# Flattening an attention stage: score and maximum tiles of three or four slots in one stretch, weighted sums in another

## What was changed

The loops over heads become straight code. A head is cut into ten groups of slots (3, 3, 3, 3, 4, twice). For a group, TensorE first does all scores of its slots with five to eight maximum tiles among and behind them, then all weighted sums of the group before. Four buffers of probabilities become seven; two query/key stacks become three, and a stack is loaded two heads ahead of its first exact use. The maxima of the next head but one begin in the last two groups of a head; 13 of head 1 are computed before head 0 begins. The two score buffers and the three shared banks stay. Operands of the elimination steps grow from 64 to 128 rows, the new rows zero.

```diff
-MAX_FROM, MAX_PER = 5, 3
-PREV_SLOT = 3
-LU_SLOTS = (4, 29)
+SHARED = 3
+STACKS = 3
+RING = 7
+GROUPS = (3, 3, 3, 3, 4) * NQB
+STARTS = tuple(sum(GROUPS[:p]) for p in range(len(GROUPS)))
+PHASES = len(GROUPS)
+LEAD = 2
+MAX_IN = (7, 6, 7, 5, 8, 7, 6, 5, 5, 8)
+LU_AT = {3: 0, 7: 1}
+OUT_AT = {1: 1, 6: 0}
+ROW_AT = PHASES - LEAD
...
-            def scores(n, u, s):
-
-                pe.wait_ge(exp_done, n * SLOTS + s - 1 + EXP_CREDIT)
+            def scores(n, s):
+                i, u = n * SLOTS + s, n % STACKS
+                if s == 0:
+                    pe.wait_ge(row_in[u], 32 * (n // STACKS + 1))
+                if i >= 2:
+                    pe.wait_ge(exp_done, i - 1)
...
+            def weighted(n, p):
+                for s in range(STARTS[p], STARTS[p] + GROUPS[p]):
+                    i, qb, m = n * SLOTS + s, s // KT, s % KT
+                    if s == 0:
+                        pe.wait_ge(v_ready, V_CLEARED + n + 1)
+                    if m == 0 and n + qb:
+                        pe.wait_ge(oT_ready, n * NQB + qb)
+                    pe.wait_ge(exp_done, i + 1)
+                    for x in range(2):
+                        last = pe.matmul(av[x * VW:(x + 1) * VW, :], vst[n % 2][:, m, :], pr[i % RING][:, x * 512:(x + 1) * 512],
+                                         start=(m == 0), stop=(m == KT - 1))
+                    last.then_inc(av_done, 1)
...
+            def group_scores(n, p):
+                items = agenda(n, p)
+                for x in range(GROUPS[p]):
+                    for _ in range(1 + (x > 1)):
+                        if items:
+                            through_bank(*items.pop(0))
+                    scores(n, STARTS[p] + x)
+                for item in items:
+                    through_bank(*item)
...
+            for item in opening():
+                through_bank(*item)
+            for n in range(NH):
+                for p in range(PHASES):
+                    group_scores(n, p)
+                    if n + p:
+                        weighted(*((n, p - 1) if p else (n - 1, PHASES - 1)))
```

More of the change, by code:

```diff
@@ L359, in _ @@
             ch.do(dve.tensor_copy(G[:, :], pB[0:RD, 0:RD]))
-            dve.tensor_copy(M[:, 0:RD], G[:, :])
-            dve.tensor_copy(M[:, ML:ML + RD], ident[0:RD, 0:RD])
+            dve.tensor_copy(M[0:RD, 0:RD], G[:, :])
+            dve.tensor_copy(M[0:RD, ML:ML + RD], ident[0:RD, 0:RD])
             dve.wait_ge(pt_mm, 1)
@@ L692, with first_max, agenda, opening @@
 NMAX = KT * (T // MAXW)
-MAX_FROM, MAX_PER = 5, 3
-PREV_SLOT = 3
-LU_SLOTS = (4, 29)
 SCALE = float(HD) ** -0.5
[L699 to L720, removed]
-SHARED = 3
-assert USES % SHARED == 0
+SHARED = 3
+STACKS = 3
[8 more added lines that the diff above has]
+ROW_AT = PHASES - LEAD
+assert sum(MAX_IN) == NMAX and sum(GROUPS) == SLOTS
+V_CLEARED = 4
+EARLY = sum(MAX_IN[ROW_AT:])
+def first_max(p):
+    return sum(MAX_IN[ROW_AT:p]) if p >= ROW_AT else EARLY + sum(MAX_IN[:p])
+def agenda(n, p):
+    h = n + 1 + (p >= ROW_AT)
+    items = [("max", h, first_max(p) + x) for x in range(MAX_IN[p])] if h < NH else []
+    if p in LU_AT:
+        items.append(("lu", n, LU_AT[p]))
+    if p in OUT_AT and n >= OUT_AT[p]:
+        items.append(("out", n - OUT_AT[p], OUT_AT[p]))
+    if p == ROW_AT and n + 1 < NH:
+        items.append(("row", n + 1, None))
+    return items
+def opening():
+    return ([("max", 0, x) for x in range(NMAX)] + [("max", 1, x) for x in range(SHARED)] + [("row", 0, None)]
+            + [("max", 1, x) for x in range(SHARED, EARLY)])
 SPLITS = NH // 2
@@ L743, in attention @@
         ident = g["ident"]
-        q = [sb(f"q_stack{u}", [P, T], F32R) for u in range(2)]
-        k = [sb(f"k_stack{u}", [P, T], F32R) for u in range(2)]
+        q = [sb(f"q_stack{u}", [P, T], F32R) for u in range(STACKS)]
+        k = [sb(f"k_stack{u}", [P, T], F32R) for u in range(STACKS)]
         vst = [sb(f"v_stat{u}", [P, KT, VW]) for u in range(2)]
-        pr = [sb(f"probs{i}", [P, QB]) for i in range(4)]
+        pr = [sb(f"probs{i}", [P, QB]) for i in range(RING)]
         mxp = sb("max_parts", [P, KT, T // MAXW])
@@ L758, in attention @@
         av = psum("av", [P, 512])
[L759 to L763, removed]
+        stack_in = [sem(f"stack_in{u}") for u in range(STACKS)]
+        row_in = [sem(f"row_in{u}") for u in range(STACKS)]
+        ones_ready, sc_done, exp_done, av_done = (sem(x) for x in ("ones_ready", "sc_done", "exp_done", "av_done"))
+        use_done, use_free, nm_ready, nmT_ready, oT_ready, v_ready, ob_ready, rc_done, chain = (
+            sem(x) for x in ("use_done", "use_free", "nm_ready", "nmT_ready", "oT_ready", "v_ready", "ob_ready", "rc_done", "chain"))
         out_st = [sem(f"out_st{u}") for u in range(2)]
@@ L778, in attention, with load_stacks @@
         lu_copied = sem("lu_copied")
-        BASE = NMAX
-        EXP_CREDIT, AV_CREDIT, USE_CREDIT, OT_CREDIT, OUT_CREDIT = 2, 4, SHARED, 1, 16
         block = ctx.enter_context(nc.Block())
-        def bank(j):
-            return shared[(BASE + j) % SHARED]
         @block.sync
         def _(sp):
-            def load_stacks(n, u):
-                r = bass.ds(n * HD, HD)
+            def load_stacks(n):
+                u, r = n % STACKS, slice(n * HD, (n + 1) * HD)
+                if n >= STACKS:
+                    sp.wait_ge(sc_done, (n - STACKS + 1) * SLOTS)
                 for dst, parts in ((q[u], ("q_hi", "q_hi", "q_lo")), (k[u], ("k_hi", "k_lo", "k_hi"))):
@@ L794, in load_stacks, with max_row @@
                         sp.dma_start(dst[i * HD:(i + 1) * HD, :].bitcast(F32), g[part][r, :]).then_inc(stack_in[u], 16)
-            def max_row(n, u):
+            def max_row(n):
+                u = n % STACKS
                 sp.wait_ge(nmT_ready, n + 1)
@@ L801, in max_row, with store @@
                                  nmT[part * KT:(part + 1) * KT, :].bitcast(F32)).then_inc(row_in[u], 16)
[L803 to L817, removed]
+            def store(n):
                 sp.wait_ge(ob_ready, (n + 1) * NQB)
-                dst = g["attn_scratch"][bass.ds((n // H) * T, T), bass.ds((n % H) * HD, HD)].rearrange("(t p) d -> p t d", p=P)
-                sp.dma_start(dst, ob[u][:, :, :]).then_inc(out_st[u], 16)
+                dst = g["attn_scratch"][(n // H) * T:(n // H + 1) * T, (n % H) * HD:(n % H + 1) * HD].rearrange("(t p) d -> p t d", p=P)
+                sp.dma_start(dst, ob[n % 2][:, :, :]).then_inc(out_st[n % 2], 16)
             def load_weights(i):
-                if not isinstance(i, int):
+                if i:
                     sp.wait_ge(wlo_ready, i)
@@ L838, in store_weights @@
                     at += n
-            load_next(0, 0)
+            sp.wait_ge(ones_ready, STACKS)
+            for n in range(STACKS):
+                load_stacks(n)
             load_weights(0)
[L842 to L852, removed]
+            max_row(0)
+            for n in range(NH):
+                if n:
+                    store(n - 1)
+                if n % 2:
+                    store_weights(n // 2)
+                    if n + 1 < NH:
+                        load_weights(n // 2 + 1)
+                if n + 1 < NH:
+                    max_row(n + 1)
+                if n + STACKS < NH:
+                    load_stacks(n + STACKS)
+            store(NH - 1)
             for u in range(2):
-                sp.wait_ge(out_st[u], 16 * NH // 2 + OUT_CREDIT)
-            sp.wait_ge(w_out, 96 * SPLITS + OUT_CREDIT)
+                sp.wait_ge(out_st[u], 16 * NH // 2)
+            sp.wait_ge(w_out, 96 * SPLITS)
         @block.gpsimd
@@ L860, in _ @@
             for u in range(2):
[L861 to L864, removed]
+                pool.memset(vst[u][:, :, :], 0.0).then_inc(v_ready, 1)
+                pool.wait_ge(v_ready, 2 * u + 1)
+                pool.memset(vst[u][:, :, HD:HD + 1], 1.0).then_inc(v_ready, 1)
+            pool.wait_ge(v_ready, V_CLEARED)
             pool.tensor_copy(vst[0][:, :, 0:HD], V[:, 0, :, :]).then_inc(v_ready, 1)
[L867 to L882, removed]
+            for n in range(NH):
+                if n + 1 < NH:
+                    if n:
+                        pool.wait_ge(av_done, n * SLOTS)
+                    pool.tensor_copy(vst[(n + 1) % 2][:, :, 0:HD], V[:, n + 1, :, :]).then_inc(v_ready, 1)
+                if n % 2 == 0:
+                    i = n // 2
+                    pool.wait_ge(w_in, 48 * i + 48)
+                    if i:
+                        pool.wait_ge(w_out, 96 * i)
+                    pool.tensor_copy(whi[:, :], wraw[:, :]).then_inc(whi_ready, 1)
+                    pool.wait_ge(whi_ready, i + 1)
+                    pool.tensor_tensor(wlo[:, :], wraw[:, :], whi[:, :].bitcast(F32), ALU.subtract).then_inc(wlo_ready, 1)
         @block.scalar
         def _(act):
-            act.sem_inc(exp_done, EXP_CREDIT)
-            act.sem_inc(oT_ready, OT_CREDIT)
             act.wait_ge(d_ready, 1)
@@ L892, in evacuate, with exps @@
```

(202 more changed lines are left out.)

22 lines of the change are left out of this document (9 added, 13 removed).

## The program it belongs to

```python
scores = jnp.einsum('bhnd,bhmd->bhnm', q, k) * HD ** (-0.5)
attn = jax.nn.softmax(scores, axis=-1)
out = jnp.einsum('bhnm,bhmd->bhnd', attn, v)
```

## The kernel as it stood

| | |
|---|---|
| median of 3 runs | 4464.11 us (4457.55 to 4473.41) |
| span of the profiled execution | 4459.1 us |
| PE (TensorE matmul) busy | 4197.3 us, 94% of the span |
| DVE (VectorE) busy | 2098.4 us, 47% |
| ACT (ScalarE) busy | 1412.1 us, 32% |
| first and last weighted-sum matmul start | 684.9 us, 3054.2 us |
| mean granted TensorE clock, 900 to 1600 us | 0.97 |
| the same, 840 to 860 us, inside one head | 1.00 |
| maximum matmuls L957, 900 to 3000 us | 1792, idle before them 84.3 us |

### One profiled run, no edit

How to read it: one execution, slowest core, us unless ns; L and a number is a source line. 1 busy time by engine, 2 the same in 40 slices (tenths; PEclk the granted TensorE clock), 3 DMA queues, 4 the chain that set the end, 5 groups by cost and what they waited for, 6 DMA issues and landing times. The chain is left out here.

```text
span 4459.1 us, 52938 instructions
## 1 busy us (share of the span) xinstructions
PE 4197.3 (94%) x16606; PEld 2301.2 (52%) x16606; DVE 2098.4 (47%) x4268; ACT 1412.1 (32%) x1588; POOL 108.2 (2%) x114
## 2 busy tenths in 40 slices
PE   6899989999999999999999999998978999999998
PEld 2566653434343434343434343444666777777775
DVE  4444456656575656565656565661551221212221
ACT  0111104444444444444444444443431111111111
POOL 0000000000000000000000000000000000000000
PEclk8899978999999999999999999998999999999998
DMA  4233311021202120212021202114556233333232
GB/s 151 77 106 106 101 64 42 20 58 39 58 19 58 39 58 19 58 39 58 19 58 39 58 19 53 43 39 146 205 187 193 81 122 123 123 118 116 88 122 69
DMA packets 237204, 355.59 MB, mean 80 GB/s; under 512 B 117747, under 2 KB 127987, under 8 KB 223382
## 3 DMA queue, kind: packets, MB, share of 16 engines
q1 hardware_dynamic: 236814, 354.24, 26.7%
q10 hardware_dynamic: 264, 0.05, 0.0%
HBM read 243.50 MB, written 109.89 MB: 79 GB/s over the span
## 5 line engine op out<-in xcount | busy, mean ns | idle before, releaser
L1115 DVE TENSOR_REDUCE max_parts<-shared 128x1 f32<-128x512 f32 x2048 | 1291.6, 684 | 422.4 <-PE shared L957 415.2
L906 ACT ACTIVATE probs<-scoresT 128x1024 f32<-128x1024 f32 x1024 | 1048.6, 1024 | 1332.2 <-PE scoresT L949 1330.4
L1029 PE MATMUL av<-probs,v_stat 128*64 128x512 f32 x4096 | 1119.6, 625 | 3.9 <-ACT probs L906 0.4
L957 PE MATMUL shared<-k_stack,q_stack 108*128 108x512 f32 x2048 | 812.5, 452 | 85.3 <-DMA k_stack<-k_hi_scratch 84.3
L957 PEld LDWEIGHTS shared<-k_stack,q_stack 108*128 108x128 f32 x2048 | 349.3, 194 | 701.7 <-DVE max_parts L1115 514.8
L949 PE MATMUL scoresT<-q_stack,k_stack 110*128 110x512 f32 x2048 | 689.6, 418 | 2.9 <-DMA q_stack<-neg_maxT 2.9
L949 PEld LDWEIGHTS scoresT<-q_stack,k_stack 110*128 110x128 f32 x2048 | 367.6, 193 | 242.5 <-issue 147.7
L1792 DVE CAST hid_hi<-hid 128x512 fp32r<-128x512 f32 x144 | 61.5, 427 | 842.4 <-ACT hid L1650 842.4
L1765 PE MATMUL acc<-hid_hi,w_ring 128*128 128x512 f32 x1296 | 428.3, 402 | 0.2 <-DMA w_ring<-w_lo_scratch 0.2
L1029 PEld LDWEIGHTS av<-probs,v_stat 128*64 128x64 f32 x4096 | 204.4, 136 | 389.6 <-issue 387.7
L1650 ACT ACTIVATE hid<-hid_ps,b_fc 128x512 f32<-128x512 f32 x144 | 99.1, 688 | 905.4 <-PE hid_ps L1702 905.4
(11 more groups left out here) (240 smaller groups left out, 2887.3 us busy)
## 6 DMA issues: line engine op xcount, KB each, us to landing
w_ring<-w_hi_scratch SPq DMA_DIRECT2D x144, 288.0 KB, 2.6
w_ring<-w_lo_scratch SPq DMA_DIRECT2D x144, 256.0 KB, 3.3
q_stack<-q_hi_scratch SPq DMA_DIRECT2D x64, 288.0 KB
k_stack<-k_hi_scratch SPq DMA_DIRECT2D x64, 288.0 KB
x_blk<-in_x SPq DMA_DIRECT2D x9, 1152.0 KB, 6.4
w_part<-in_L_cond_w_fc SPq DMA_DIRECT2D x32, 324.0 KB, 4.1
w_hi_scratch<-w_part_hi SPq DMA_DIRECT2D x32, 324.0 KB, 2.7
w_lo_scratch<-w_part_lo SPq DMA_DIRECT2D x32, 324.0 KB, 3.1
```

Of the source, the lines that this page charges most:

```text
L906: act.activation(pr[s % 4][:, :], sc[s % 2][:, :], ACT.Exp, scale=SCALE).then_inc(exp_done, 1)
L957: pe.matmul(bk[:, :], q[u][0:STK, qt * P:(qt + 1) * P], k[u][0:STK, kc * MAXW:(kc + 1) * MAXW], start=True, stop=True).then_inc(use_done, 1)
L1029: last = pe.matmul(av[x * VW:(x + 1) * VW, :], vst[u][:, m, :], pr[s % 4][:, x * 512:(x + 1) * 512], start=(m == 0), stop=(m == KT - 1))
L1115: dve.tensor_reduce(mxp[:, qt, kc:kc + 1], bk[:, :], op=ALU.max, axis=AX.X).then_inc(use_free, 1)
```

## Expected

TensorE was taken to set the pace between the first and last weighted sum. Savings of 260, 84 and 25 us less costs of 96 and 9 us gave 264 us saved: 4200 us, 8 times in 10 between 4130 and 4290.

## Timing with the edit

Faster: a run takes 5.6% less time than it did.

The changed kernel takes 4209.65 us (4206.62 to 4220.24) against 4462.04 us for the kernel before, measured beside it, a ratio of 0.944 (95% interval 0.942 to 0.946). The profiled span fell from 4459.1 to 4209.4 us, by 249.7 us. Between the first and the last weighted sum it fell from 2369.3 to 2106.9 us, by 262.4 us; what lies ahead of that stretch grew by 9.0 us and what lies behind it by 3.7 us.

What follows compares the result with a forecast made beforehand.

Steps and rivals of the forecast that it cites:

- the new waits: In each group, bursts of maxima and the third score waiting for the first exponential add 0.3 us, about 96 us.
- the wait for stacks: TensorE's wait for the next stack, 84 us, goes, since three stacks let the load start a head earlier.
- Turns from fp32r tiles to the weighted sums and back: On TensorE, each turn costs about 0.37 us; turns fall from 32 to 10 a head, saving 260 us.
- one of the two named: The third score of a group waits for the first exponential; counted within the 0.3 us a group.
- the other: Maxima come in bursts that three banks must absorb, VectorE needing 0.63 us each; within the 0.3 us a group.
- The lost clock: Part of TensorE's lost clock, 0.97 against 1.00 inside a head, goes with the stack wait: some 25 us saved.
- The elimination steps, put at nothing: The forecast's sum has no term for the elimination steps.
- The opening: Ahead of the attention, the 13 early maxima add 9 us.
- The way to the other side: Banks don't absorb the bursts; VectorE's reductions set each stretch, 416 us replaces 96, about 4520 us; slower given 0.06.

## Afterwards

### Why the prediction was right, and where its steps were off

The time came out at 4210 us where 4200 us was forecast. The forecast was a sum of five terms, and the sum held better than its terms: the new waits were put too low, so was what goes with the wait for stacks, and the two errors largely cancel. That part is luck.

The main cause is two parts of like size. Setting the weighted sums of three or four slots (a slot is 128 keys by 1024 queries) in one stretch took 129.9 us off the attention, net: with groups of one slot and everything else of the change kept, the stretch was 2236.8 us, in the changed kernel 2106.9 us. The rest of the change took off 132.5 us, from 2369.3 us in the kernel before to the 2236.8 us with groups of one slot: TensorE no longer stands for the next query/key stack (84 us) and no longer runs at half clock after such a wait (some 40 us), and the elimination steps got cheaper (some 8 us).

*Turns from fp32r tiles to the weighted sums and back, forecast at 0.37 us each and 260 us.* Held. Without the grouping, a slot repeated after 2.15 us, exactly four fp32r tiles at 0.23 us, 0.37 us for the turn and 0.86 us for the weighted sum. Groups of two slots gave 0.34 us a turn net of their waits; at 0.34 to 0.37 us, 22 turns fewer in each of 32 heads are 239 to 260 us.

*New waits, forecast at 0.3 us a group and 96 us.* Mis-sized. The net gain of 129.9 us against 239 to 260 us leaves 109 to 130 us of waits, 0.34 to 0.41 us a group. The larger part is one of the two named, the third scores that wait for the first exponential: 0.12 and 0.11 us in a group's timeline, 0.23 x 320, some 74 us. The rest fits the other, maxima that wait for a bank: in groups with seven or eight maxima the last three took 1.03 us instead of 0.79. A second maximum ahead of the second scores removed that wait but brought only 25.8 us; its weight loads then waited longer for VectorE's banks and for the last exponential of a group. Groups of two slots have hardly such waits, and took 4159 us, less than the changed kernel in spite of 16 turns a head instead of 10.

*The wait for stacks, forecast at 84 us and laid to the two buffers alone.* The size held, the reason was incomplete. With the old schedule and two stacks in straight code, 58.3 us of it was left and the attention took 2320.4 us, 48.9 us less than before. The flattening had also moved the weights' transfers from the end of a head, right ahead of the stack's loads, to its beginning; I had passed over that move. That it is the reason is read from the order of the transfers, and no run changed it alone. The remaining 83.6 us (2320.4 to 2236.8) went with the third stack and the even spread of the maxima; the 58.3 us of idle time and some 24 us of slow clock in the run with two stacks are nearly all of it. That the third stack can do this is shown by a pair that differs in it alone: 142.2 us, of which 101.4 us idle. That the spread as such cost or gained nothing here is read from rows and was not run: a slot with three maxima took 2.38 us, with two 2.15 us, and 2.38 less 5 x 0.23 is the same 1.23 us as 2.15 less 4 x 0.23.

*The lost clock, forecast at 25 us.* Too low: some 40 us. In the kernel before, the weighted sum behind a wait of 6.82 us took 1.91 us from start to start instead of 1.01. Over the attention the granted clock was 0.98; summed from the trace, its stretches at half clock are worth 51 us, of which 11.5 us fall into time when TensorE stood idle anyway. I had counted a part of it, and the part was larger. With two stacks instead of three, 41 us of the 142.2 us lost were not idle time, at a clock of 0.97 instead of 1.00.

*The elimination steps, put at nothing.* They are two a head, each a pair of small fp32 matmuls. Of the 132.5 us, 84.3 us were idle time and some 40 us the clock; what is left is about their size. With operands of 64 rows the second matmul of a step was followed by the scores after 0.313 us in the kernel before, with 128 rows after 0.195 us in the old schedule in straight code. For 64 steps that is 7.6 us. With it, with 26.0 us less idle time and some 15 us less slow clock, the old schedule in straight code has its 48.9 us, and nothing to speak of is left for the straight code itself.

*The opening, forecast at 9 us for 13 early maxima.* The first weighted sum came 9.0 us later, but the agreement is luck. From the first maximum to the first weighted sum the changed kernel took 56.2 us, the kernel before 46.8. With groups of one slot and 12 early maxima it took 50.2 us, and with groups of three and four and no early maxima 52.9 us: most of the delay is the second group of scores and maxima ahead of the first weighted sum, which the forecast did not count.

*The way to the other side*, that VectorE's reductions set the length of each stretch and the kernel ends at 4520 us, did not come: the weight loads of the maxima waited 57.2 us in all for a bank, some of it lost. But it was near. With eight maxima in each of eight phases and none in the other two, a group took 7.04 us instead of 6.17, and the kernel 4392 us.

### What to carry to other kernels

Read the price of a change of kind from starts: how long the last matmul of one kind and the run of the other take, against their spacing in a longer run; then count turns. Grouping trades turns for bursts, and its best size lies where the next buffer begins to bind: here two slots, as many as there are score buffers, took 4159 us, three and four 4210 us, one 4335 us. When a wait for a transfer is priced, look at what stands ahead of that transfer in its queue, and count the slow clock behind the wait as well as the idle time; a mean clock counts it in idle time too, where it costs nothing.

### What the runs showed of the hardware

A turn from 128-column fp32r tiles to 64-column fp32 tiles and back cost 0.34 to 0.37 us: 0.10 us ahead of the weighted sums, some 0.15 us at their end, and 0.12 us behind the first fp32r tile. The Trainium skill says in "TensorEngine Tiling (Array Packing)", section "Key Properties", that a change of tiling mode drains TensorE. The trace agrees. The two kinds differ in number format as well as in columns, and the elimination steps tell them apart, as they are plain fp32 with 128 columns. The last matmul of a step, then what follows it, with 64 rows (the kernel before), with 128 rows (the old schedule in straight code) and with 128 rows ahead of a weighted sum (groups of one slot):

```profile
1054.24 0.38 PE L979 MATMUL shared<-basis_X,basis_stepT 64*128 64x65 f32 x2
1054.55 0.73 PE L949 MATMUL scoresT<-q_stack,k_stack 110*128 110x512 f32 x2
```

```profile
1122.41 0.39 PE L973 MATMUL shared<-basis_X,basis_stepT 128*128 128x65 f32 x2
1122.61 0.71 PE L936 MATMUL scoresT<-q_stack,k_stack 110*128 110x512 f32 x2
```

```profile
1620.86 0.39 PE L973 MATMUL shared<-basis_X,basis_stepT 128*128 128x65 f32 x2
1621.18 1.08 PE L949 MATMUL av<-probs,v_stat 128*64 128x512 f32 x4
```

From fp32 to fp32r with 128 columns on both sides it is 0.20 us, from 128 to 64 columns within fp32 0.32 us, and from 64 to 110 rows 0.31 us. So here the price of some 0.12 us goes with the rows and columns of the weight tile, and hardly with the number format.

After TensorE had stood idle for 6.82 us its matmuls ran at a granted clock of 0.50, the level of 1.2 GHz, for 3.91 us, and then at 1.00, the level of 2.4 GHz; in the changed kernel, where TensorE stands idle for 9.9 us in 2106.9 us, the clock was 1.00 throughout. The Trainium skill, "TensorE: Matmul & The Clock Gate", section "What's actually happening", has the throttled clock as the default, which activity releases; the 1.91 us against 1.01 us agree.

A busy TensorE hid a wait: in the changed kernel its matmul rows show 9.9 us idle, while its weight loads waited 132.0 us for exponentials, and some 74 us of that was lost time, seen only in the distance between starts.
